# Identity matmuls on TensorE in the waits of an eight-stage hybrid layer stack

**Profile.** The page is one execution under the profiler, slowest core; times in us unless marked ns, Lnnn a source line. Parts: engine busy times, 40 slices in busy tenths (PEclk is TensorE's granted clock), DMA queues, the critical chain, the costliest instruction groups (busy, mean ns, idle before and its releaser), DMA issues.

```text
span 1382.2 us, 22391 instructions
## 1 busy us (share of the span) xinstructions
PE 1238.9 (90%) x8474; PEld 890.8 (64%) x8474; DVE 927.3 (67%) x2150; ACT 720.5 (52%) x1078; POOL 520.0 (38%) x532
## 2 busy tenths in 40 slices
PE   6688999998885857989999999989997899999998
PEld 3222333332364746878888888868775799987886
DVE  4766787776777776865566657576665466667665
ACT  3468898988722233823333333355554444465554
POOL 5411262248443435322333333155555000045554
PEclk9889999999977978979999999999998899999999
DMA  3036723200010003000000000111100000103200
GB/s 74 1 92 139 118 27 41 30 1 1 1 39 1 1 1 131 35 1 2 1 1 2 1 2 2 62 63 62 62 1 0 1 1 1 62 1 124 69 8 16
DMA packets 19755, 44.16 MB, mean 32 GB/s; under 512 B 4736, under 2 KB 10080, under 8 KB 18016
## 3 DMA queue, kind: packets, MB, share of 16 engines
q1 hardware_dynamic: 19648, 42.73, 12.3%
HBM read 35.25 MB, written 7.47 MB: 31 GB/s over the span
## 4 chain that ended last, share of the span: by engine, by line
PE 68%; DVE 15%; ACT 7%; POOL 4%; issue 4%; SPq 1%; DMA 0%; POOLq 0%; ACTq 0%; DVEq 0%
PE pair L1800 11%; PE pair L631 6%; PE pair L1961 6%; ACT arena L437 5%; PE pair L1600 4%; PE pair L2167 4%; PE pair L616 4%; PE pair L1632 3%; PE pair L2140 3%; DVE arena L513 2%; PE pair L1674 2%; PE pair L1622 2%; PE pair L1657 2%; PE pair L1662 2%; PE pair L1638 2%
## 5 line engine op out<-in xcount | busy, mean ns | idle before, releaser
L437 ACT ACTIVATE arena<-pair 128x1024 f32<-128x1024 f32 (+3 forms) x320 | 258.1, 956 | 50.0 <-PE pair L616 42.7
L513 DVE TENSOR_SCALAR arena<-arena 128x1024 f32<-128x1024 f32 (+3 forms) x320 | 209.9, 678 | 70.1 <-ACT arena L437 67.9
L1800 PE MATMUL pair<-rounded 128*128 128x512 f32 x864 | 222.5, 394 | 0.0
L1871 POOL TENSOR_TENSOR arena<-arena 128x512 f32<-128x512 f32 x128 | 165.4, 1293 | 129.8 <-ACT arena L1810 128.9
L1800 PEld LDWEIGHTS pair<-rounded 128*128 128x128 f32 x864 | 161.8, 189 | 34.1 <-ACT arena L1810 0.2
L631 PE MATMUL pair<-arena 128*32 128x512 f32 (+3 forms) x1280 | 156.1, 561 | 11.4 <-POOL arena L374 10.2
L1827 DVE TENSOR_TENSOR pair<-pair,arena 128x512 f32<-128x512 f32 x144 | 100.4, 698 | 95.1 <-POOL arena L1871 91.0
L616 PE MATMUL pair<-rounded 64*128 64x512 f32 (+1 forms) x640 | 133.2, 473 | 26.8 <-DVE rounded L503 12.3
L616 PEld LDWEIGHTS pair<-rounded 64*128 64x128 f32 x640 | 56.3, 190 | 154.1 <-ACT arena L437 108.3
L1398 POOL TENSOR_TENSOR arena<-arena 128x512 f32<-128x512 f32 x64 | 80.3, 1286 | 157.4 <-ACT rounded L1431 157.4
L374 POOL TENSOR_SCALAR_AFFINE_SELECT arena<-arena 128x256 f32<-128x256 f32 x128 | 63.5, 523 | 200.0 <-DVE arena L513 200.0
(11 more groups left out here) (338 smaller groups left out, 2250.7 us busy)
## 6 DMA issues: line engine op xcount, KB each, us to landing
arena<-combine SPq DMA_DIRECT2D x32, 512.0 KB, 5.8
rounded<-split_parts SPq DMA_DIRECT2D x36, 192.0 KB
split_parts<-rounded SPq DMA_DIRECT2D x16, 384.0 KB, 4.6
arena<-in_G_w SPq DMA_DIRECT2D x3, 1152.0 KB, 10.2
x<-in_x SPq DMA_DIRECT2D x4, 256.0 KB, 3.5
arena<-in_C_wqkT SPq DMA_DIRECT2D x1, 1024.0 KB, 4.9
arena<-in_C_wnat SPq DMA_DIRECT2D x1, 1024.0 KB, 4.8
out<-x SPq DMA_DIRECT2D x4, 256.0 KB, 2.3
```

Of the source, the lines that this page charges most:

```text
L437: act.activation(pring[:, r % 6, :, c:NB], pair[m % 3][:, :, c:NB], ACT.Exp, scale=float(1.0 / np.sqrt(np.float32(DQK)))).then_inc(a_exp, 1)
L513: dve.tensor_scalar(pring[:, r, :, c:NB], pring[:, r, :, c:NB], 1.0 / top, top, ALU.max, ALU.min).then_inc(a_clip, 1)
L1800: ins = pe.matmul(bank[mm % 2] if a == 0 else bank[2 + mm % 4], source[:, GI * e + P * i:GI * e + P * (i + 1)], xr[:, v, NB * b:NB * (b + ...
L1871: pool.tensor_tensor(g_s[:, mm % 3, :], g_s[:, mm % 3, :], weights_of(rep, b)[:, e - 1, :], ALU.mult).then_inc(g_sw, 1)
```

**Timings so far.**

- time, median of 3 runs: 1384.83 us (1382.88 to 1385.12)
- profiled execution: 1383.9 us, its span 1382.2 us
- mean granted TensorE clock: 0.947 of full speed
- TensorE matmul busy: 1238.9 us (90%), 8474 instructions
- VectorE busy: 927.3 us (67%)
- ScalarE busy: 720.5 us (52%)
- GpSimd busy: 520.0 us (38%)
- chain that ended last: TensorE 68%, VectorE 15%, ScalarE 7%, GpSimd 4%, issue 4%

**Reference program.**

```python
x = x + _L0_attn_a_ref(_layernorm(x), ...)   # latent attention, 16 heads, causal
x = x + _L0_ffn_ref(_layernorm(x), ...)      # feed forward: shared part + 8 experts
x = x + _L0_attn_b_ref(_layernorm(x), ...)   # chunked linear recurrence
x = x + _L0_ffn_ref(_layernorm(x), ...)      # the same feed forward again
x = x + _L1_attn_a_ref(_layernorm(x), ...)   # linear attention, 16 heads
x = x + _L1_ffn_ref(_layernorm(x), ...)      # mixture of 8 experts
x = x + _L1_attn_b_ref(_layernorm(x), ...)   # softmax attention
x = x + _L1_ffn_ref(_layernorm(x), ...)

def _L0_ffn_ref(x, ...):
    sh = _ln(silu(x @ sw1.T + sb1) * (x @ sw2.T + sb2))
    shared_out = sh @ sw3.T + sb3
    x_moe = x[index_b, index_t]               # 256 gathered tokens
    top1_idx, weights = gate(x_moe)           # sigmoid, argmax, softmax
    z = _ln(silu(x_moe @ ew1 + eb1) * (x_moe @ ew2 + eb2))   # all 8 experts
    expert_out = (z @ ew3 + eb3)[top1_idx]
    return shared_out.at[index_b, index_t].set(
        shared_out[index_b, index_t] * weights[0] + expert_out * weights[1])
```

**Change tried.** A new helper `fill` issues n fp32 matmuls of the 128x128 identity with the identity repeated four times (128x512) into a bank that nothing reads before it is written again. They signal no semaphore and wait for none. TensorE executes in program order, so they stand between the instructions before and after them. There are 3 at the start, as soon as the identity is built, 1 after the fold, 4 after the first two groups of the first layer norm, 12 in each of the two feed forward stages after the experts' hidden values, and 2, 2, 2 and 3 behind the four groups of the layer norm k = 4.

```diff
+        def fill(pe, n, home):
+
+            for _ in range(n):
+                pe.matmul(home, ident[:, :], ident[:, :].unsqueeze(1).broadcast_to([P, 4, P]))
+
         def ln_tensor(pe, k, after_group=lambda g: None):
 
             for g in range(G):
                 ln_group_tensor(pe, k, g)
                 after_group(g)
+                if k == 4:
+                    fill(pe, 3 if g == G - 1 else 2, bank[4])
...
             ln_group_tensor(pe, 0, 0)
             ln_group_tensor(pe, 0, 1)
+            fill(pe, 4, bank[5])
             project(0)
...
                     pe.wait_ge(f_hsb, 4 * rep + 2 * m + a + 1)
                     pe.matmul(bank[2 * m + a][:, :], f_xm[:, P * m:P * (m + 1)],
                               f_w12[:, a, 0:NE, :]).then_inc(f_hid, 1)
+            fill(pe, 12, bank[4])
+
...
             pe.wait_ge(ident_done, 3)
+            fill(pe, 3, bank[3])
             mla_fold_tensor(pe)
+            fill(pe, 1, bank[3])
             mla_tensor(pe)
```

**Effect.** Run time stayed within half a per cent, down by 0.48%.

The kernel after takes 1376.75 us (median of 6 runs, 1373.93 to 1378.87), the kernel before 1384.62 us beside it (6 runs, 1382.88 to 1385.12): a ratio of 0.9952 (95% interval 0.9942 to 0.9962), 7.9 us less. The profiled execution took 1376.66 us, its span is 1374.9 us, and its mean granted clock 0.959 where it was 0.947. TensorE shows 8556 matmul rows instead of 8474: 82 more, two for each of 41 fills.

The account below looks back on a forecast made before the run. The prediction took TensorE, waiting and then working at half speed on the path that ends last, as the bound. Gains of 2.9, 2.6 and 2.3 us sum to 7.8, less 0.8 makes 7: 1378 us, between 1371.5 and 1383.5.

Parts of the forecast that it names:

- 2.9 us at the start: Start of the kernel: 1.9 us gained on the first projection, about 1 on the transposes and the projection behind it.
- 2.6 in the feed forward stages: Both feed forward stages: each gains 1.1 us on its transposes and perhaps 0.2 on the multiplication behind them.
- 2.3 in stage five: First matmuls of stage five, after layer norm k = 4: about 2.3 us gained, mainly half of 4 us at clock 0.50.
- the step that failed: Feed forward waits: the last fills end some 2 to 4 us before the next transposes, and the clock stays up.
- The forecast's way to a slower kernel: Feed forward: twelve half-speed fills take 22.6 us, overrun the waits by 7.6 and 9.2; about 1397 us; chance of slower 0.08.
- 37 fills: Whole change: 37 added matmuls, lying in waits if they run at full speed; twelve take 11.3 us.

**Why the prediction was right, and why its parts were not.**

The forecast was 1378 us, between 1371.5 and 1383.5; measured were 1376.75 us, 7.9 us less than before. The total and its direction were right. The mechanism was right as well: the same 41 instructions cut to 4 columns each took 1383.22 us, level with 1383.68 us for the kernel before beside it, and the clock fell as without fills. So the fills pay by their work, through the clock that it keeps up, and not by their place in the order of instructions. The parts were not right. The forecast added 2.9 us at the start, 2.6 in the feed forward stages and 2.3 in stage five. In the first trace of the kernel after, 7.3 us shorter than that of the kernel before, the start left 2.0, the two feed forward stages lost 0.4, stage five and what follows it gave 3.0, and 2.6 came at a place that nobody had counted. That the sum came so close is luck.

**The main cause.** The nine fills behind the layer norm k = 4 are the only one of the three places that made the kernel faster by itself: alone they took it from 1384.13 to 1379.09 us (ratio 0.9963, interval 0.9950 to 0.9977). With them the granted clock is 1.00 from 544 to 548 us, where it was 0.50, and the 192 rows of the first matmuls of stage five take 44.09 us where they took 46.54. With all fills of the change 4 columns wide the granted clock from 531 to 560 us is 0.76, as before the change, instead of 1.00.

**Feed forward, forecast 2.6 us: the step that failed.** It said that twelve fills would end 2 to 4 us before the next transposes and that the clock would stay up over so short a pause. The fills were a little faster than forecast and left pauses of 4.68 and 3.10 us. In the first trace of the kernel after the clock outlasted these pauses for four transposes (0.66 and 0.74 us instead of 1.12 and 1.11), which was worth nothing, since the next four wait for VectorE. Then it fell to 0.50, and the eight shared transposes on the path (those of `f_sh`) took 1.97 us as before. In a second trace it had fallen ahead of the first four in one of the two stages (1.12 us). With these 24 fills alone the kernel took 1384.08 us, beside 1384.13 before; without them the rest of the change took 1376.93. With 17 and 15 fills and two between the two halves of the transposes of `f_z`, which left no pause above 1.1 us, the shared transposes took 1.09 us, the two stages 2.1 us less, and the kernel 1372.8. The Trainium skill, "TensorE: Matmul & The Clock Gate", section "HAM oscillation — how this bites in real kernels", describes a case like it: a wait between bursts that is long enough sends the clock back to half, and the next burst starts slow. The trace agrees in part: behind waits of 4.68 and 3.10 us the clock did go back to half, but in the trace told above only after the first four transposes.

**Start, forecast 2.9 us.** The forecast was 1.9 us on the first projection and about 1 on what follows it. That came about in some executions only. In the first trace of the kernel after, the eight fills left a pause of 1.55 us, the first projection fell from 3.75 to 1.95 us, and at 36 us the trace was 3.14 us ahead. In another trace, with the start's fills alone, the same fills ended earlier and left 3.16 us, the first projection took 3.55 us, and only 1.4 us were won. All eight traces with these fills are of one kind or the other: 1.30 to 1.61 us of pause and 1.95 or 1.96 us, or 3.07 to 3.36 us of pause and 3.10 to 3.75 us. So the step that failed in the feed forward stages failed here too, in half of the traces.

What was won did not all arrive either. With the start's eight fills alone the kernel took 1384.26 us, and 1383.52 when run again, both level with the kernel before. In both of their traces the way from there to the first feed forward stage's hidden values (36 to 411 us) took 1.9 us longer than in the trace of the kernel before (376.4 against 374.53 us), and the clock was lower there (0.96 against 1.00 from 140 to 180 us). But this way varies by itself. Up to 411 us the traced kernels with these fills and no further ones in the first stage are the same program, and so are those without any fill up to there: the six traces of the one reach the hidden values at 406.48 to 411.15 us, the four of the other at 408.48 to 410.63. In a kernel with fills in most of its waits the start made no difference: 1362.84 us with it, 1362.93 without; in the trace with it the first projection took 3.75 us as before the change. Beside the fills of k = 4 the start's eight made 1376.93 of 1379.09 us, five executions each, which overlap; whether they add something there is open. The Trainium skill, same page, section "What's actually happening", says that the activity is judged in stretches that run on regardless of the kernel, so that the moment of a change differs from run to run. That bears on this: two traces of the same kernel after took 375.68 and 373.29 us from 36 to 411 us. That the same makes both traces of the start alone slow there is an argument, not shown.

**Layer norm k = 4, forecast 2.3 us.** The place was right, and so was the size there: the 192 rows of the first matmuls of stage five became 2.45 us shorter. From the first of these matmuls to the scores of the softmax attention five traces with these fills and none further on are shorter than before, three by 3.0 to 3.1 us, one by 4.4 and one by 5.4; what is over 2.45 us lies further on, at places without fills. One such place is from 900 to 940 us, where the granted clock was 0.91 before, 0.93 in the first trace of the kernel after and 1.00 in the second. The fills alone brought 5.0 us in the median (five executions, 1376.18 to 1382.23). Their one trace is 3.5 us shorter than that of the kernel before; where the rest lies in the other executions was not seen.

**What the forecast did not have: 2.64 us behind the start of the softmax attention.** Before, the six rows of the second scores took 2.93 us behind a wait of 2.93 us; after, they took 1.66 us behind the same wait, though nothing is filled there. Three traces with the fills of both the start and k = 4 have no low clock at that point and a fourth is in between (301.47 us from the first scores to the end, against 299.8 to 300.0 without the low clock and 302.6 with it); the traces with one of the change's three places alone all have it. What decides it was not settled: k = 4 alone takes the same 533.1 us as the whole change from stage five to the first scores and still has the low clock. That it is the clock is shown: eight fills at that place and in the layer norm before it, put into the kernel before, brought 6.3 us by themselves, and the way from the first scores to the end took 299.99 us.

**Slower by fills at half speed.** The forecast's way to a slower kernel was that the fills run at half speed and overrun the feed forward waits. It did not come about. A fill took 0.87 us in the feed forward stages and 1.44 on average in the first three of the start, which lay in a wait for loads. The forecast also counted 37 fills where there are 41; no term hung on it.

**What to carry to other kernels.**

Matmuls without use pay where they reach to the next matmul on the path: fill a wait nearly to its end or leave it alone, since fills that stopped 3 to 5 us short brought nothing in the feed forward stages (1384.08 us), and with no pause over 1.1 us left the same place brought its gain. A fixed number of fills does not end at a fixed time: the same eight at the start left 1.3 to 1.6 us in some executions and 3.1 to 3.4 in others, and the matmuls behind them were fast in the first and slow in the second. Look for waits in front of matmuls that run at half speed on the chain, and add them up place by place from the granted clock: 91 fills in such waits made 1358.98 of 1384.24 us. Time won early, ahead of a long stage in which the clock falls now and then by itself, may not arrive, so a place is judged by a run with it alone.

**What the runs showed of the hardware that had not been expected.**

The clock's drops are not fixed to the program. Two traces of the same kernel differ by 2.4 us between 36 and 411 us (375.68 and 373.29), where neither has a fill; the granted clock from 60 to 100 us was 0.87 in the one and 0.96 in the other.

The granted clock in the profile of the kernel before is 1.00 from 8 to 20 us, while its first projection took 3.75 us for what takes 1.88 later. In the kernel after, the record shows 0.57 from 8 to 12 us. So in the first microseconds the duration of a known matmul told more than the record.

With the 41 fills cut to 4 columns each the clock fell as without them (0.79 against 0.78 from 405 to 445 us).
